# Zeros in four early waits of TensorE, and the score products of the weights moved behind half of the second graph's first product

**Profile.** One profiled execution on the slowest core, in us unless ns is written; L12 is line 12 of the kernel. 1 busy time (PEld: TensorE's weight loads), 2 busy tenths in 40 slices (PEclk: granted clock), 3 DMA queues, 4 the chain that ended last, 5 costly groups with the idle time before them and its releaser, 6 DMA issues.

```text
span 90.2 us, 1540 instructions; the slowest of 8 cores (85.0 to 90.2 us)
## 1 busy us (share of the span) xinstructions
PE 75.0 (83%) x492; PEld 68.3 (76%) x492; DVE 68.7 (76%) x199; ACT 45.2 (50%) x91; POOL 33.8 (37%) x54
## 2 busy tenths in 40 slices
PE   3974934999999869719999999999999999999500
PEld 3753612999989749609988879889999999999500
DVE  2074838088349999999699965996999788999950
ACT  6032561299303882002239899999965152037150
POOL 3000002400094971994009433004170058766550
PEclk9999997557999999997599999999999999999998
DMA  0969988996972000000000000000000000000533
GB/s 1 225 148 336 197 218 133 305 200 176 330 292 116 11 0 0 0 0 0 0 0 11 0 0 0 0 0 0 7 4 0 0 4 0 7 0 0 233 116 116
DMA packets 4424, 7.18 MB, mean 80 GB/s; under 512 B 576, under 2 KB 2240, under 8 KB 4416
## 3 DMA queue, kind: packets, MB, share of 16 engines
q1 hardware_dynamic: 4416, 7.08, 28.1%
HBM read 6.03 MB, written 1.05 MB: 79 GB/s over the span
## 4 chain that ended last, share of the span: by engine, by line
PE 49%; DMA 15%; DVE 13%; SPq 10%; issue 5%; POOL 3%; POOLq 1%; ACT 1%; DVEq 0%; ACTq 0%
PE bank L230 16%; PE bank L232 16%; PE bank L231 15%; DMA bias<-in_bias 15%; SPq L192 6%; DVE x L663 5%; SPq L188 2%; DVE r_lo L626 1%; PE bank L311 1%; POOL r L921 1%; DVE r L639 1%; PE bank L349 1%; DVE r L633 1%; SPq L199 1%; SPq L204 1%
## 5 line engine op out<-in xcount | busy, mean ns | idle before, releaser
L230 PE MATMUL bank<-r_hi,m_hi 128*128 128x256 f32 x64 | 18.4, 287 | 0.4 <-DVE r_lo L626 0.4
L232 PE MATMUL bank<-r_hi,m_lo 128*128 128x256 f32 x64 | 18.2, 285 | 0.0
L231 PE MATMUL bank<-r_lo,m_hi 128*128 128x256 f32 x64 | 18.2, 284 | 0.0
L230 PEld LDWEIGHTS bank<-r_hi,m_hi 128*128 128x128 f32 x64 | 12.2, 191 | 0.7 <-issue 0.6
L232 PEld LDWEIGHTS bank<-r_hi,m_lo 128*128 128x128 f32 x64 | 12.3, 192 | 0.0
L231 PEld LDWEIGHTS bank<-r_lo,m_hi 128*128 128x128 f32 x64 | 12.2, 191 | 0.1
L939 POOL TENSOR_TENSOR u<-u,bias 128x256 f32<-128x256 f32 x8 | 7.1, 891 | 12.0 <-ACT u L464 11.9
L927 POOL TENSOR_TENSOR rstd<-var_eps,minus_half 128x1 f32<-128x1 f32 (+1 forms) x12 | 7.2, 599 | 11.8 <-DVE var_eps L653 11.6
L438 ACT ACTIVATE m_hi<-at 128x512 fp32r<-128x512 f32 x8 | 5.1, 632 | 8.4 <-DMA at<-in_adj_t 8.1
L612 DVE TENSOR_TENSOR m_lo<-at,m_hi 128x512 fp32r<-128x512 f32 x8 | 5.5, 690 | 4.8 <-ACT m_hi L438 4.6
L230 PE MATMUL bank<-v_hi,m_hi 128*128 128x258 f32 x32 | 9.1, 283 | 0.0
(11 more groups left out here) (97 smaller groups left out, 209.4 us busy)
## 6 DMA issues: line engine op xcount, KB each, us to landing
at<-in_adj_t SPq DMA_DIRECT2D x8, 256.0 KB, 9.3
xt<-in_x_t SPq DMA_DIRECT2D x4, 256.0 KB, 7.0
xin<-in_x SPq DMA_DIRECT2D x2, 512.0 KB, 11.8
e_leaky<-in_w SPq DMA_DIRECT2D x2, 256.0 KB, 10.5
out<-xin SPq DMA_DIRECT2D x1, 512.0 KB, 2.9
out<-xin SPq DMA_DIRECT2D x4, 128.0 KB, 1.9
bk_rep<-in_bk SPq DMA_DIRECT2D x1, 384.0 KB, 8.9
kern_raw<-in_kern SPq DMA_DIRECT2D x2, 128.0 KB, 3.7
```

The costliest lines, as they stand in the source:

```text
L230: pe.matmul(dst[:, 0:r_hi.shape[-1]], l_hi, r_hi, start=(start and n == 0), stop=False)
L231: pe.matmul(dst[:, 0:r_lo.shape[-1]], l_hi, r_lo, start=False, stop=False)
L232: last = pe.matmul(dst[:, 0:r_hi.shape[-1]], l_lo, r_hi, start=False, stop=(stop and n == len(terms) - 1))
```

**Starting point.**

| what | value |
|---|---|
| time, median of 3 runs | 92.01 us (91.43 to 92.31) |
| profiled execution, its own time | 91.97 us |
| span of its slowest core (core 7) | 90.2 us |
| spans of cores 0 to 7 | 85.0, 90.1, 88.8, 86.4, 88.0, 87.1, 86.7, 90.2 us |
| granted clock of cores 0 to 7 | 0.984, 0.931, 0.929, 0.968, 0.950, 0.958, 0.967, 0.940 |
| busy on core 7 | TensorE 83%, VectorE 76%, ScalarE 50%, GpSimd 37% |
| chain that ended last, core 7 | TensorE 49%, DMA 15%, VectorE 13%, DMA queue 10% |

**Task.**

```python
# layer 0
Ah = A + eye
dh = rsqrt(sum(Ah, axis=-1))
out = relu(einsum('bnm,bmf,fc->bnc', dh[:, :, None] * Ah * dh[:, None, :], X, kernel) + bias)
x = layernorm(x + out)
# layer 1
Xw = X @ Wv + bv
sj, si = Xw @ aw[:d, 0], Xw @ aw[d:, 0]
e = leaky_relu(sj[:, None, :] + si[:, :, None] + ab[0], 0.2)
S = A * exp(e);  T = S / (sum(S, axis=-1, keepdims=True) + 1e-12)
H = X @ Wk[0] + bk[0] + (T @ X) @ Wk[1] + bk[1] + (T @ T @ X) @ Wk[2] + bk[2]
x = layernorm(x + relu(H))
```

**Change tried.** The helper that issues matmuls of zeros takes a count. Four more batches of four stand in TensorE's queue: behind each half of the first graph's product, and behind the second and the third block of its degrees. The score products go behind the three blocks of the second graph's product, directly in front of the second graph's first degrees. The queues of the other engines stay as they are.

```diff
-            def warm_up_clock():
+            def warm_up_clock(count):
 
                 pe.wait_ge(warm_up_set, 1)
-                for n in range(WARM_UPS):
+                for n in range(count):
                     pe.matmul(bank[WARM_UP_BANK][:, :], warm_up[:, 0:P], warm_up[:, :], start=True, stop=True)
 
-            warm_up_clock()
+            warm_up_clock(WARM_UPS)
             for f in range(FB):
                 xk0_hi_hi(f)
                 xk0_lo_hi(f)
                 xk0_hi_lo(f)
-            for j in range(NB):
-                degrees(0, j)
-            score_weights()
+                warm_up_clock(4)
+            degrees(0, 0)
+            degrees(0, 1)
+            warm_up_clock(4)
+            degrees(0, 2)
+            warm_up_clock(4)
+            degrees(0, 3)
             for i in range(3):
                 xk1(i)
+            score_weights()
             degrees(1, 0)
             aggregate(0, 0)
             aggregate(0, 1)
```

**Effect.** Faster: a run takes 0.6% less time than it did.

The changed kernel takes 91.16 us, median of 20 runs, against 91.72 us for the kernel before, median of 20 runs beside them. The ratio is 0.994, 95% interval 0.9911 to 0.997: 0.6% faster, within 1% and inside the predicted range. The profiled execution took 91.69 us with a span of 89.9 us.

The account below looks back on a forecast made before the run. The slowest of eight cores bounds the time: core 1 by half-clock TensorE (to about 87.6 us), core 7 by late bias and VectorE (88.5 to 90.2 us). Slowest near 89.2 us plus 1.8 us gives 91.0 us, range 89.6 to 92.5.

Parts of the forecast that it names:

- The early half clock as a cost: TensorE on core 1, 14.3 to 22.2 us: 7.9 us of work at clock 0.50 would take about 4 us at full clock.
- Core 1 as the place where it bound: Core 1, at 90.1 us, is bound by TensorE at half clock; net gain some 2.5 us, to about 87.6 us.
- The price of the zeros: TensorE's queue: 0.9 us a batch, about 3.7 us for sixteen matmuls, mostly in idle time; 1.3 us real delay on core 7.
- The move of the score products: TensorE's queue: takes out their 1.19 us wait for the weights, but puts VectorE's copies straight before the first aggregation.
- the way to the other side: Zeros delay ready data, 1.3 us on core 7; longer waits drop the clock in the aggregations: 93.3 us; slower 0.18.
- Core 7's late loads, as a chain that TensorE doesn't move: Core 7: bias lands at 24.45 us, VectorE works until 37.84 us; nothing TensorE gains before 24 us reaches this chain.
- The later drop of the clock: Core 7 near 42 us: products at 0.21 instead of 0.12 us, 3.4 us at half clock, worth 1.7 us if it falls elsewhere.
- the sum: Whole kernel: slowest core ends near 89.2 us, plus 1.8 us the execution takes beside its span, gives 91.0 us.

**Why the prediction was right in its range, and where steps failed.**

The prediction was 91.0 us with 89.6 to 92.5 us; 91.16 us was measured. It was made against 92.01 us for the kernel before, which took 91.72 us beside the changed one: 1.0 us of gain was forecast and 0.56 us came. Its largest chance, 0.46, was on "faster"; what came, a change within 1%, had 0.36.

The main cause: sixteen matmuls of zeros in four early waits kept TensorE at full clock in the early stretch, on all eight cores when they were added alone and on six of eight in the whole change. By themselves they made the kernel 1.1% faster (ratio 0.9886, 0.9815 to 0.9958). Moving the score products, the small products of the score weights, lengthened a chain to the first residual and cost about 0.7 us of the mean span of a core, so that the whole change kept 0.6%.

- **The early half clock as a cost: right. Core 1 as the place where it bound: a step that failed.** The prediction said that core 1 was bound by TensorE in 7.9 us at a granted clock of 0.50, the 1.2 GHz level, and that ending this would give 2.5 us there. After the change that stretch shows 1.00, the 2.4 GHz level. But core 1's chain in the kernel before ran through a block of the second graph's adjacency that landed at 20.49 us, then through ScalarE and VectorE, and not through TensorE. After the change its chain begins with the bias, at 23.95 us. Its span went from 90.1 to 88.7 us; no run shows that the clock gave this 1.4 us. The half clock stood in the chains of cores 3, 4 and 6 (0.21 us a product instead of 0.12 us), which were not the slowest. With the zeros alone all eight cores show 1.00 from 10 to 22.2 us. The Trainium skill, "TensorE: Matmul & The Clock Gate", section "What's actually happening", says that "the default state is throttled, and activity releases the throttle"; the trace agrees, as seven of eight cores were at 0.50 to 0.97 from 14.3 to 22.2 us before, and all were at 1.00 with nothing but zeros added.
- **The price of the zeros: right.** A batch of four matmuls of zeros was sized at 0.9 us; the chain of core 0 shows 0.92 and 0.93 us for each. On that core, whose data came early, all four, 3.7 us, stood in the chain.
- **The move of the score products: the main step that failed.** The prediction took it as removing a wait of 1.19 us and only mentioned that VectorE's copies now stand in front of the first aggregation, at no price of their own. Measured, the move alone lengthened the mean span from 88.01 to 88.73 us, and on top of the zeros, across two measurements, from 87.45 to 88.15 us. The reason is in a queue that the diff does not touch. VectorE takes the score products before it makes the low parts of the first graph, and ScalarE's self loops and GpSimd's sum of loop and bias follow on those. With the change VectorE idled 1.91 us for the score products on core 0, and the first sum for the residual started 6.53 to 6.56 us behind their start on five of eight cores; with the copies put behind the low parts this was 4.74 to 6.01 us on the eight cores.
- **The clock drop in the aggregations, named as the way to the other side: seen in part.** The prediction feared that longer waits would drop the clock in the first aggregations. On two cores of the changed kernel, 2 and 7, the clock fell behind the moved score products, to 0.21 us a product; with the zeros alone no core fell there before 22.2 us.
- **Core 7's late loads, as a chain that TensorE doesn't move: right for the slowest core of the profile, not for the kernel.** The prediction said that core 7 waits for the late bias, so that nothing gained earlier on TensorE reaches its end. In the changed kernel core 6 waits for x until 26.52 us and is the slowest. But when the first graph took its bias and residual from data that lands early, the slowest core's last turn still came at 39.93 us instead of 40.06 us, there behind an adjacency block that landed at 18.55 us; on core 0 of that kernel, at 39.77 us, the chain ran through TensorE's lengthened queue.
- **The later drop of the clock: right in kind, wrong in size.** The prediction gave the half clock of core 7 near 42 us 1.7 us, and hoped that it would fall elsewhere. Such a drop costs about 1.1 us (49.8 to 50.1 us behind the last turn, or transpose, of the first graph instead of 48.8 us), and in the profiles it hit four cores instead of two: the slowest, core 6, is one. Ten more matmuls of zeros in the late waits took it off all eight cores.
- **Why the sum still came out: in part luck.** The gain on core 1 was 1.4 us instead of 2.5 us and is not shown to come from the clock, and the move was given no price. The time is the slowest of eight cores, and that one fell from 89.66 to 89.27 us on average, while the mean core did not gain (88.01 to 88.15 us) and the fastest lost 1 us (85.84 to 86.83 us); the two sides come from two measurements.

What stays open: by the time alone, the whole change and the zeros alone are not told apart; the mean spans, taken in two measurements, and the start of the first residual (24.22 us with the zeros alone, 25.04 us with the whole change) tell them apart.

**What to carry to other kernels.**

An engine that is busy at half clock is not yet what its core waits for: follow the chain of that core before counting the gain. Before moving a small product in one engine's queue, look in the other engines' queues for what stands behind its reader: a fixed queue turns a harmless product into the release of everything after it. Where the time is the slowest of several cores, keep the spans of all cores: here a move that cost the mean core 0.7 us left the time as it was (ratio 1.0000). Filling waits with zeros paid here where the engine would have run its next stretch at half clock and that stretch was in the chain, and it must be priced on cores that have no wait there.

**What the runs showed of the hardware.**

GpSimd's sum of loop and bias, 128x512 elements, took 1.27 us when VectorE ran no subtraction beside it and 3.02 us on core 0 of the changed kernel (as on cores 3 and 5), where VectorE ran three subtractions of two operands in SBUF in the same time, 1.88 us together. The sum is in the chain, so 1.75 us of it counts as waiting. The Trainium skill, "SBUF — State Buffer", section "SBUF: two separate sides", says that the two engines share a port pair that one of them holds for a whole instruction while the other is blocked; the trace agrees in size, 1.27 + 1.88 = 3.15 us against 3.02 us. The lines are VectorE's and GpSimd's timelines of core 0, the first sum in that core's chain, and GpSimd's timeline of core 6; a timeline puts two of the sums in one row:

```profile
19.89 1.88 DVE L617 TENSOR_TENSOR m_lo<-at,m_hi 128x512 fp32r<-128x512 f32 x3
...
19.93 4.26 POOL L926 TENSOR_TENSOR r<-r,bias 128x512 f32<-128x512 f32 x2 [3.08 <-ACT r L456]
...
19.93 3.02 POOL r L926
...
23.26 2.54 POOL L926 TENSOR_TENSOR r<-r,bias 128x512 f32<-128x512 f32 x2 [4.75 <-DMA bias<-in_bias]
```
